# Moving part of a histogram and 44 gathers into the weight-loading phase, and joining two passes of a graph-attention layer into one phase

## What was changed

Three things are done. (1) A third of the histogram, 64 of the 196 steps (EARLY), is made in the constants phase on DVE and PE, and its result is kept in `T.hist`; the sort makes 132 steps and adds `T.hist` to its sum. (2) 44 columns of `node_vec` (EARLY_NV) are gathered by POOL in the constants phase; iso still gathers 98, and the sort gathers 54 in place of 98. (3) The two passes of layer 2 share one block, with separate semaphores, index tiles and `other` tiles (new class `Pass`), but one `own` tile and one set of PSUM tiles. In the last five steps of the first pass DVE indexes, and POOL gathers the `other` rows of, the first five chunks (FIN = 5) of the second pass; their `own` rows come after the wait for all scatters of the first pass. SP goes on to the second pass's loads at once. The `own` tile is now 528 floats wide in both passes, and the part of it that POOL clears at the start is 136 in place of 128 columns wide.

```diff
+EARLY, EARLY_NV = 64, 44
...
@@ build_constants, DVE, after its memsets
+                dve.wait_ge(ends_loaded, 16 * 4)
+                v.tensor_scalar(word[:, :], both, 127, None, ALU.bitwise_and)
+                dve.drain()
+                v.tensor_copy(lane[:, :, :].rearrange("p k j -> p (k j)"), word[:, :])
...
+                dve.wait_ge(iotas, 1)
+                def step(cs):
...
+                    if c.has(4):
+                        dve.wait_ge(hist_done, c.count(4))
+                    for k in range(2):
+                        v.tensor_scalar(oh_lane[:, s, k, :], iota_l[:, :], at(lane[:, k, :]), None, ALU.is_equal)
+                        last = v.tensor_scalar(oh_quot[:, s, k, :], iota_q[:, :], at(quot[:, k, :]), None, ALU.is_equal)
+                    last.then_inc(oh1, 1)
+                run_chunks(dve, EARLY, 8, [0], step)
+                dve.wait_ge(hist_done, EARLY)
+                for k in range(2):
+                    v.tensor_copy(T.hist[:, k, :], ps_hist[k][:, 0:g.NQ])
@@ build_constants, POOL, after its masks
+                pool.wait_ge(ends_loaded, 16 * 4)
+                for j in range(EARLY_NV):
+                    fetch_node_vec(nc, pool, T, j, node_vec, bound, nv_fetched)
+                pool.wait_ge(nv_fetched, 16 * EARLY_NV)
@@ build_constants, PE, before its wait for the weights
+                    pe.wait_ge(oh1, c.count())
+                    for k in range(2):
+                        last = nc.tensor.matmul(ps_hist[k][:, 0:g.NQ], oh_lane[:, c.slot % 4, k, :], oh_quot[:, c.slot % 4, k, :],
...
+                run_chunks(pe, EARLY, 8, [0], step)
@@ build_sort
-                for j in range(2 * (TT // GT), TT):
+                for j in range(EARLY_NV + 2 * (TT // GT), TT):
...
-                run_chunks(dve, TT, RING, [0], step)
-                dve.wait_ge(hist_done, TT)
+                run_chunks(dve, TT - EARLY, RING, [0], step)
+                dve.wait_ge(hist_done, TT - EARLY)
                 for k in range(2):
-                    v.tensor_copy(hist[:, k, :], ps_look[k][0][:, 0:NQ])
+                    v.tensor_tensor(hist[:, k, :], ps_look[k][0][:, 0:NQ], T.hist[:, k, :], ALU.add)
@@ build_layer2, POOL
+                def step(cs):
+                    c, fin = cs
                     if c is not None:
...
+                        fetch_other(to_dst, c)
+                        fetch_own(to_dst, c, bound)
+                    if fin is not None:
+                        leave(to_dst, fin, bound)
+                        if c is None:
+                            fetch_other(to_src, ahead(fin))
+                run_chunks(pool, n, R, [IDX, FIN], step)
+
+                for s in range(R):
+                    pool.wait_ge(to_dst.scattered[s], 64 * turns(n, s, R))
+                for i in range(FIN):
+                    fetch_own(to_src, Chunk(i, i, 0, R), bound2)
+
+                def step(cs):
+                    c, fin = cs
+                    if c is not None and not fetched_ahead(c):
+                        fetch_other(to_src, c)
+                        fetch_own(to_src, c, bound2)
+                    if fin is not None:
+                        leave(to_src, fin, bound2)
@@ build_layer2, DVE
+                        if idx is not None and not (by_src and fetched_ahead(idx)):
+                            index(L, idx)
+                        if idx is None and fin is not None and not by_src:
+                            index(to_src, ahead(fin))
@@ build_program
-        order = ["iso", "sort", "l0", "l1", "l2d", "l2s", "l3"]
+        order = ["iso", "sort", "l0", "l1", "l2", "l3"]
```

More of the change, by code:

```diff
@@ L1785, in build_layer2, with ahead, fetched_ahead @@
         made = P.sem("made")
-        pe_ = {k: P.sem("pe_" + k) for k in ("step", "value", "rows")}
-        ac_ = {k: P.sem("ac_" + k) for k in ("spread", "exp", "share", "elu", "rstd", "out", "log")}
-        ve_ = {k: P.sem("ve_" + k) for k in ("score", "drop", "num", "top", "z", "y", "stats", "shift")}
-        gathered, scattered = P.sems("gathered", R), P.sems("scattered", R)
+        def ahead(fin):
+            i = fin.i - (n - FIN)
+            return Chunk(i, i, 0, R)
+        def fetched_ahead(c):
+            return isinstance(c.i, int) and c.i < FIN
         with nc.Block() as block:
@@ L1822, in _, with fetch_other, fetch_own @@
                 nc.gpsimd.memset(zeros[:, 0:1], 0.0).then_inc(made, 1)
[L1823 to L1824 removed]
+                bound, bound2 = pool.to_reg(g.N - 1), pool.to_reg(2 * g.N - 1)
+                def fetch_other(L, c):
+                    pool.wait_ge(L.S.ready, c.count())
+                    hold(pool, w)
+                    L.S.gather(pool, c, 0, L.other, table, bound2, L.gathered)
+                def fetch_own(L, c, bound):
+                    L.S.gather(pool, c, 1, L.landing, L.own_table, bound, L.gathered)
@@ L1826, in step, with leave @@
+                def leave(L, c, bound):
+                    pool.wait_ge(L.ac_["out"], c.count())
+                    hold(pool, w)
+                    L.S.scatter(pool, c, L.rows, L.into, bound, L.scattered)
                 def step(cs):
-                    c = cs[0]
+                    c, fin = cs
                     if c is not None:
-                        pool.wait_ge(S.ready, c.count())
-                        hold(pool, w)
-                        S.gather(pool, c, 0, other, halves, bound2, gathered)
-                        S.gather(pool, c, 1, landing, own_table, bound, gathered)
@@ L1833, in step @@
-                    c = cs[1]
-                    if c is not None:
-                        pool.wait_ge(ac_["out"], c.count())
-                        hold(pool, w)
-                        S.scatter(pool, c, own, into, bound, scattered)
+                        fetch_other(to_dst, c)
[4 more added lines that the diff above has]
+                            fetch_other(to_src, ahead(fin))
```

500 lines of the change are left out of this document (277 added, 223 removed).

## What the kernel has to compute

```
h = x @ W ; s = leaky_relu(a_src . h[src] + a_dst . h[dst])   (per head)
alpha = softmax of s over the edges (and the node itself) that share a node
out = sum(alpha * h[other end]) + bias ; x = layernorm(x + elu(out))
```

## Baseline

| what | value |
|---|---|
| median of 3 runs | 5233.67 us (5229.65 to 5246.51) |
| the profiled execution, its own time | 5223.79 us |
| span of its profile | 5222.1 us |
| mean granted TensorE clock | 0.757 of full speed |
| busy: DVE, PE, POOL, ACT | 71%, 71%, 66%, 53% of the span |
| constants: first instruction to the first DMA of iso | 0 to 83.4 us |
| sort: histogram / main loop on DVE | 663 to 831 us / 838 to about 1346 us |
| first pass of layer 2 / second pass | 2745 to 3564 us / 3564 to 4383 us |

### One profiled run, no edit

The page is one execution under the profiler, slowest core; times in us unless marked ns, Lnnn a source line. Parts: engine busy times, 40 slices in busy tenths (PEclk is TensorE's granted clock), DMA queues, the critical chain, the costliest instruction groups (busy, mean ns, idle before and its releaser), DMA issues. The chain is left out here.

```text
span 5222.1 us, 75823 instructions
## 1 busy us (share of the span) xinstructions
PE 3699.3 (71%) x15842; PEld 2507.2 (48%) x15842; DVE 3713.7 (71%) x13360; ACT 2761.2 (53%) x7455; POOL 3460.2 (66%) x3400
## 2 busy tenths in 40 slices
PE   2999868988499988577764555553555554888886
PEld 2777614555244444366654555553555552444443
DVE  3988799888488887455535777774777774777776
ACT  2999704877366666455542333332444443555554
POOL 3655273777556665477766777775777775677775
PEclk9999879999788888777765555555555555998888
DMA  5999991333478886333323333332333332222221
GB/s 79 348 344 342 302 233 43 108 106 104 118 211 221 218 219 181 92 89 93 92 73 80 110 106 108 109 106 67 81 80 80 80 80 47 48 52 49 51 49 33
DMA packets 1091496, 657.18 MB, mean 126 GB/s; under 512 B 561356, under 2 KB 966628, under 8 KB 1091225
## 3 DMA queue, kind: packets, MB, share of 16 engines
q1 hardware_dynamic: 884032, 361.07, 27.1%
q0 software_dynamic: 131712, 265.79, 16.7%
q10 hardware_dynamic: 75501, 27.80, 2.3%
HBM read 297.61 MB, written 385.47 MB: 131 GB/s over the span
## 5 line engine op out<-in xcount | busy, mean ns | idle before, releaser
L1133 POOL DMA_INDIRECT l_xd<-y,l_of x196 | 237.7, 1213 | 227.8 <-DVEq L1119 182.1
L908 PE MATMUL sort_look<-sort_running,sort_oh_row 128*128 128x391 f32 x784 | 367.1, 550 | 3.7
L542 POOL DMA_INDIRECT iso_xs<-x,w_ends x196 | 198.9, 1015 | 243.8 <-issue 129.7
L1857 PE MATMUL l2s_ps_cols<-l2s_pick,l2s_over 128*128 128x4 f32 x392 | 90.4, 301 | 279.0 <-DVE l2s_y L2040 276.8
L1857 PE MATMUL l2d_ps_cols<-l2d_pick,l2d_over 128*128 128x4 f32 x392 | 90.4, 301 | 271.4 <-DVE l2d_y L2040 269.2
L865 POOL DMA_INDIRECT rec_d<-sort_out_d,sort_at x196 | 198.2, 1011 | 126.1 <-DVEq L1050 72.8
L981 DVE TENSOR_SCALAR sort_oh_quot<-sort_iota_q,sort_quot 128x391 bf16<-128x391 f16 x784 | 278.4, 355 | 0.1
L1139 POOL DMA_INDIRECT x<-l_out,l_to x196 | 216.4, 1104 | 91.9 <-issue 58.2
L1133 POOL DMA_INDIRECT l_xs<-x,l_of x196 | 206.6, 1054 | 89.2 <-issue 58.3
L1139 POOL DMA_INDIRECT row<-l_out,l_to x196 | 213.4, 1089 | 72.3 <-issue 54.9
L908 PEld LDWEIGHTS sort_look<-sort_running,sort_oh_row 128*128 128x128 f32 x784 | 212.9, 319 | 97.2 <-issue 92.6
(11 more groups left out here) (473 smaller groups left out, 14080.1 us busy)
## 6 DMA issues: line engine op xcount, KB each, us to landing
big<-iso_row SPq DMA_DIRECT2D x98, 528.0 KB
big<-l_f_y SPq DMA_DIRECT2D x96, 528.0 KB
l_f_row<-big SPq DMA_DIRECT2D x48, 1024.0 KB
row<-iso_row SPq DMA_DIRECT2D x98, 272.0 KB, 8.2
row<-sort_blank ACTq DMA_DIRECT2D x24, 1088.0 KB
iso_x_in<-x SPq DMA_DIRECT2D x98, 256.0 KB
x<-iso_x SPq DMA_DIRECT2D x98, 256.0 KB
y<-iso_y SPq DMA_DIRECT2D x98, 256.0 KB
```

The lines of the kernel that those rows point to most:

```text
L542: pool.indirect_dma_start(xs[:, s, t, :], None, T.x, bass.IndirectOffsetOnAxis(ap=T.ends[:, 1, e * TPC + t:e * TPC + t + 1], axis=0), boun ...
L908: mm(here[k], oh_row[:, gr.slot, k, t:GE:GT], running[:, c.slot % 2, k, :], start=True, stop=False)
L1133: pool.indirect_dma_start(out[:, c.slot, t, :], None, table, bass.IndirectOffsetOnAxis(ap=self.of[:, c.slot, which, t:t + 1], axis=0), bou ...
L1857: mm(over_rows[:, t, :], over[:, k, ts], pick[:, :], start=True, stop=True)
```

## Expected

No engine bounds the whole: DVE bounds the histogram, POOL ends the sort's main loop, both run at nearly one pace in layer 2. 5223.8 + 10 - 57 - 17.5 = 5159.3 us, with 9.9 us 5169 us; range 5150 to 5192 us.

## On the chip

Change in run time: -1.1%.

The changed kernel takes 5175.28 us, median of 4 runs (5169.56 to 5185.19), beside 5233.76 us for the kernel before on the same chip (4 runs, 5229.65 to 5246.51). The ratio is 0.9891, 95% interval 0.9871 to 0.9910: faster by 58.5 us. Forecast were 5169 us and a range of 5150 to 5192.

A forecast was written before the change was run, and what follows sets the result against it.

The forecast's parts named there:

- Words landed: Constants phase: the edges' words, which DVE needs to start, have landed at 16.8 us, bounds 12.4 to 25 us.
- Rival (a): Constants phase: edges' words land late, at 30 us, behind SP's strided weight loads; kernel at 5183 us; chance 0.07.
- Constants: Constants phase: 64 moved histogram steps delay the weights' chain, so the phase ends about 10 us later, bounds +4 to +18.
- POOL's cover: Constants phase's end: POOL's gathers and drain end at 86 us, covered by DVE's end at 92.3 us, by 6 us.
- rival (c): Constants phase: POOL's gathers are several times slower and don't fit; at 3.5 us each, about 5258 us; chance 0.03.
- Sort: Sort's histogram: 132 steps and 54 gathers take 111 us in place of 168, -57 us, bounds 50 to 62.
- Rival (d): Sort's main loop: something not shifted, such as clearing `row2`, holds it until 800 us; kernel at 5188 us; chance 0.02.
- The factor of five: Constants phase: a page's 3100 ns in place of 620 beside two-port VectorE instructions; 44 gathers alone would take about 235 us.
- Seam: Between layer 2's passes: first scan 23 us after the first of the last four scatters, -17.7 us.
- Rival (b): Between layer 2's passes: only the first chunk's 5 us are won; kernel at 5182 us; chance 0.05.
- From the next step on DVE follows its own pace, as it did before.: Layer 2's second pass, after its first scan: step pace unchanged, so POOL's 40 us advance is worth only DVE's 17.7.
- the offset: Whole kernel: 9.9 us, by which the median before stood above its profiled execution, added to 5159.3 us.

The follow-up runs named there:

- e1: The changed kernel run once more, nothing edited: 5179.96 us, ratio 0.9910 to the kernel before.
- e8: The changed kernel with 52 in place of 64 histogram steps in the constants phase, 144 in the sort: 5173.16 us, ratio 0.9888 to the kernel before.
- e9: The changed kernel with all 98 `node_vec` gathers in the constants phase in place of 44: 5238.08 us, ratio 1.0011 to the kernel before.
- e3: The kernel before with only the third part, layer 2's passes in one phase: 5213.31 us, ratio 0.9968 to the kernel before.
- e5: The kernel before with 157 idle DVE instructions (drains) ahead of the wait for the weights: 5254.23 us, ratio 1.0027 to the kernel before.
- e6: The kernel before with only the lasting tile `T.hist` added, unused: 5230.60 us, ratio 1.0004 to the kernel before.
- e7: The changed kernel with 99 idle DVE instructions (drains) added in the constants phase: 5158.92 us, ratio 0.9853 to the kernel before.

## Looking back

### Why the prediction was right, and where it was not

The measured difference was -58.5 us (e1: -50.3) against -64.5 forecast. Its steps in turn.

- **Words landed:** 15.9 us, forecast 16.8, bounds 12.4 to 25. Rival (a) is out.
- **Constants:** first one-hot 17.68 us (17 to 19), W1a's copy 76.09 (75.8), iso's first DMA 93.93 (near 93); the phase costs 10.6 us (10). Iso kept its length: 568.5 us from its first DMA to its end in before, 566.4 and 568.4 in the changed kernel. That it is price and not profit to go past the hole was shown by e8.
- **POOL's cover:** mis-sized. The drain was taken as 8.6 to 8.9 us from the earlier trace rows and is 3.65 us after 44 gathers, so POOL ended at 79.3 and not 86 us, with 13 us of cover and not 6. That the cover is needed, the mechanism of rival (c), was shown by e9, where POOL's drain ends the phase. Its pace of over 2.9 us a gather did not come: the gathers kept 1.01 us beside loads and one-hots.
- **Sort:** 54 gathers at 1013 ns, histogram 111.7 us (111), the phase shorter by 56.8 and, in e1, 54.9 us (57). From the histogram's end to POOL's drain it is 547.3 us in place of 547.6, with TensorE's granted clock at 0.98 in place of 0.99. Rival (d), something else holding the main loop, is out. The factor of five that the prediction weighed against this row did not show.
- **Seam:** 23.2 us from scatter to scan (23), 51.6 us from scan to scan (53), POOL's advance idled away in one wait of 22.9 us. -19.0 us where I had -17.7. Rival (b) is out. With DVE's program at before's place layer 2 as a whole gave -17.9 us (e3), as forecast.
- **The step that failed** is "From the next step on DVE follows its own pace, as it did before." It did not: 6.0 us more in the first pass (734.1 to 740.1) and 1.9 in the second (747.0 to 748.9), so that layer 2 gave 10.4 us. The term left out is what the new instructions ahead do to loops behind them: they move DVE's pauses to other instructions. In the first pass the instruction of L2159 then meets 17 scatters in place of 7, which is 4.4 of the 6.0 us; in the second a pause falls behind each jump of the loop. e5 and e6 isolated it and e7 took 6.2 to 6.5 us of it back.
- **The untouched phases and the offset:** the sum had 5159.3 us for the profiled execution, and it took 5175.6, 16.3 us more. Layer 2 has 7.1 us of that and the phases that the change does not touch 11.0 (l3 18.1, l1 2.0, l0 -9.1). But the forecast added 9.9 us, by which the median of before stood above its profiled execution, and in the changed kernel the two are within 0.4 us of each other. These errors cancel for the most part, so it is partly luck that the median came within 6 us of the forecast. The sizes of the single steps above are not luck.
- **The end:** in the other profiles l0, whose code is the same in all, is 9 us shorter to 3 us longer than in before, and l3 1 us shorter to 19 us longer. Part of l3 may be placement too: in the three profiles with nothing added ahead of layer 2 it takes 838.6 to 843.7 us, in the eleven others 845.5 to 858.3. But the changed kernel alone spreads over 846.2 to 857.8, so this stays open.

### What to carry to other kernels

Fill a hole only up to its length: from the moment that the waiting engine would have been free, each moved step costs what it saves, and the engines that had no end to mind (here POOL with its drain) begin to have one. At a seam, move ahead only what the first steps of the next loop wait for, and put nothing between the last write and the first read that depends on it. When a change adds instructions early and a loop far behind gets slower, pad the stream with idle ones in a hole, once by the same number in the old kernel and by others in the new one, before looking for a cause in the data. Read the result off the pauses and not off the total time, since two places of the loop can be equally fast. The gain from 99 idle instructions here, 16 to 21 us by the medians, is a third of what the change itself brought.

### What was not expected of the hardware

- 157 idle DVE instructions in a hole made a kernel of 5233 us slower by 14 us (interval 5 to 24 us); 99 made another 16 to 21 us faster by the medians.
- DVE pauses for about 0.35 us once in every 128 instructions of its program, at instructions that move when the program ahead gets longer (fourteen profiles), and 1.4 to 2.2 us where the place falls shortly behind a loop's jump back (seven).
- A 128x512 f32 instruction of DVE with both inputs in SBUF, 0.69 us, that begins 0.10 to 0.34 us before an indirect DMA of POOL makes that DMA 0.2 to 0.4 us longer (172 of 172); with one input in PSUM it does not (15 of 15).
- POOL's drain at a block's end was 3.65 us after 44 and 8.06 us after 98 indirect DMAs, and no more than 9.2 us after hundreds.
